# Attention heads' query and key rows copied from on-chip parts in place of a trip through memory, with the split into parts laid out anew

## The chip, the core and the metric

The kernel runs on one core of a Trainium2 chip. The metric is the device time of one execution in microseconds. The core has five engines with instruction streams of their own: PE (TensorE, matrix products), DVE (VectorE), ACT (ScalarE), POOL (GpSimd) and SP (SyncE, which here only issues DMAs). They meet through semaphores.

## The reference

The program is a chain of four attention-like layers and four feed-forward layers over one residual of 4 batches x 512 tokens x 128 channels. The change touches the first three attention layers (k = 0, 1, 2). Each does, with 16 heads of 8 channels:

```
xn = layernorm(x)
q, k, v = xn @ w_qkv.T            (+ bias in layer 1; rotary turn of q and k in layer 2)
s = (q @ k.T) * 8 ** -0.5 + position_bias[h]
y = softmax(s) @ v
y = y @ w_proj.T + b_proj
x = x + layernorm(y)
```

The feed-forward layers and the fourth mixing layer (a delta rule) are not changed.

## The kernel before

**Parts.** A product of f32 numbers is formed on PE from bf16 pieces. Each of q and k (128 channels on partitions, 2048 tokens along them) is split into a high, a middle and a low bf16 part: high = bf16(x), rest = x - high, middle = bf16(rest), low = rest - middle. A head's 8 channels then become 48 rows of a tile for q, of the parts (high, high, high, middle, middle, low), and 48 rows of a tile for k, of the parts (high, middle, low, high, middle, high), so that one product of depth 48 sums the six part products that matter. The tokens are halved: half w = 0, 1 (1024 tokens each, `HALF`) has its rows from partition 64 w on. The tiles are `qs[u]` and `ks[u]`, u = head mod 5 (`NBUF` = 5).

**qkv_stage** (L421) works in 8 steps i = 0..7 (`NI`): batch i // 2, q for even i and k for odd i, 512 tokens each. In layers 0 and 1: PE makes the product into `qk_ps` (L488); ACT copies it twice, as f32 into `qk` (L512, with the scale of q) and as bf16 into `parts` (L514); DVE subtracts to get `rest` (L538) and casts the middle part (L539); POOL subtracts to get the low part (L583); SP stores high and middle (L458) and low (L460) to the scratch tensors `q_scr`, `k_scr` in memory. `rest` has two buffers. In layer 2 (`rope`) q and k are turned first (L546, L549, L594), and ACT casts the high part from SBUF (L503). After the last product of each batch PE makes v, and DVE copies it (L559). Once the stores of a half have landed, ACT and SP issue the loads of head 0's rows (L522, L525, L463). POOL ends with the load of the first bias strip (L603).

**load_q, load_k** (L1009, L1017). The 48 rows of a half take three DMAs, of 24, 16 and 8 rows of 2 KB, each from a pattern over the scratch tensor that repeats or steps over the parts. A head takes 4 x 3 = 12 DMAs (`QK_DMAS`).

**attention_stage** (L617). Its SP block is a list in program order: loads of heads 1 and 2, then for each head h: wait until ACT has copied the head's row maxima (`max_copied`), issue two small DMAs that put them into three more rows of `qs` (L668), then the loads of head h + 3 (L676, while there is one), and after head 0 the load of the projection weights. PE works in steps s; a step makes two score tiles of head s // 8 (L732), whose row minima DVE takes (L850), and, 13 steps later (`MAX_LAG`), the transposed scores of the same rows (L740), for which the maxima's rows must have landed (L751). ACT then takes the exponential (L823), PE multiplies by v (L803). PE runs in program order: where step 13 waits for the maxima's rows of head 0 (L750, L751), later score tiles wait as well. All engines meet at the end of a block (a stage) before the next one begins.

Of the kernel before, what the change touches and what calls it, by code (L numbers as in the profile page):

```python
# [420 lines left out]
def qkv_stage(net, k, v, weights, buffers, line):  # L421

    nc, d = net.nc, net.d
    rope = k == 2
    biased = k == 1
    w_in, parts_out = net.sig("w_in"), [net.sig(f"parts{w}_out") for w in range(2)]
    qk_ready, qk_copied = net.sig("qk_ready"), net.sig("qk_copied")
    mid_ready, lo_ready, v_mm = net.sig("mid_ready"), net.sig("lo_ready"), net.sig("v_mm")
# [3 lines left out]
    with ExitStack() as ctx:  # L432
        w, n_in = weights.w, weights.loads
        qk = net.sb(ctx, f"qk{k}", [P, 2, B * S])
        parts = net.sb(ctx, f"parts{k}", [P, PARTS, 2, B * S], BF16)
        rest = net.sb(ctx, f"rest{k}", [P, 2, S])
        qk_ps = net.ps(ctx, f"qk_ps{k}", 4)
# [8 lines left out]
        block = ctx.enter_context(nc.Block())  # L446
        n_out = 2 * B
        q_scale = -float(HD) ** -0.5
        NI = 2 * B

        @block.sync
        def _(sp):
            for i in range(NI):
                ch = slice(i // 2 * S, (i // 2 + 1) * S)
                scr = (d["q_scr"], d["k_scr"])[i % 2].rearrange("n c t -> c n t")
                w = i // B
                sp.wait_ge(mid_ready.sem, mid_ready.at(i + 1))
# [14 lines left out]
        @block.tensor  # L472
        def _(pe):
            pe.wait_ge(w_in.sem, w_in.at(16 * n_in))
            def v_of(g):
                if g >= 2:
                    pe.wait_ge(v_ready.sem, v_ready.at(g - 1))
                for t in range(TB):
                    tt = g * TB + t
                    last = pe.matmul(v_ps[:, g % 2, t * P:(t + 1) * P], net.xnT[:, tt * P:(tt + 1) * P], w[:, 2, :],  # L480
                                     start=True, stop=True)
                last.then_inc(v_mm.sem, 1)

            for i in range(NI):
                ch = slice(i // 2 * S, (i // 2 + 1) * S)
                if i >= 4:
                    pe.wait_ge(qk_copied.sem, qk_copied.at(i - 3))
                pe.matmul(qk_ps[:, i % 4, :], w[:, i % 2, :], net.xnT[:, ch], start=True, stop=True).then_inc(qk_ready.sem, 1)  # L488
                if rope and i >= 1:
                    rotate(pe, i - 1)  # L490
                if i % 2:
                    v_of(i // 2)
            if rope:
                rotate(pe, NI - 1)

        @block.scalar
        def _(ac):
            ac.wait_ge(w_in.sem, w_in.at(16 * n_in))

            def high_part(i):  # L500
                ch = slice(i // 2 * S, (i // 2 + 1) * S)
                ac.wait_ge(turned.sem, turned.at(i + 1))
                ac.copy(parts[:, 0, i % 2, ch], qk[:, i % 2, ch]).then_inc(high_ready.sem, 1)  # L503

            if biased:
                net.act.link(ac, ac.mul(b_qk[:, 0:1], b_qk[:, 0:1], q_scale))
            for i in range(NI):
                ch = slice(i // 2 * S, (i // 2 + 1) * S)
                ac.wait_ge(qk_ready.sem, qk_ready.at(i + 1))
                bias = b_qk[:, i % 2:i % 2 + 1] if biased else 0.0  # L510
                scale = 1.0 if i % 2 else q_scale
# [9 lines left out]
            ac.wait_ge(parts_out[0].sem, parts_out[0].at(16 * n_out))
            buffers.load_q(ac, 0, 0)  # L522
            buffers.load_k(ac, 0, 0)
            ac.wait_ge(parts_out[1].sem, parts_out[1].at(16 * n_out))
            buffers.load_k(ac, 0, 1)  # L525

        @block.vector
        def _(ve):
            def split(i):

                ch = slice(i // 2 * S, (i // 2 + 1) * S)
                if rope:
                    ve.wait_ge(high_ready.sem, high_ready.at(i + 1))
                else:
                    ve.wait_ge(qk_copied.sem, qk_copied.at(i + 1))
                if i >= 2:
                    ve.wait_ge(lo_ready.sem, lo_ready.at(i - 1))
# [40 lines left out]
        @block.gpsimd  # L578
        def _(po):
            def low_part(i):  # L580
                ch = slice(i // 2 * S, (i // 2 + 1) * S)
                po.wait_ge(mid_ready.sem, mid_ready.at(i + 1))
                po.tensor_tensor(parts[:, 2, i % 2, ch], rest[:, i % 2, :], parts[:, 1, i % 2, ch],  # L583
                                 ALU.subtract).then_inc(lo_ready.sem, 1)
# [32 lines left out]
def attention_stage(net, k, v, ao, buffers, preload):  # L617
# [373 lines left out]
class AttentionBuffers:  # L991


    def __init__(self, net, ctx, k):
# [6 lines left out]
        self.flip = net.sb(ctx, f"flip{k}", [3 * W, W], BF16)  # L1001
        self.ident = net.sb(ctx, f"ident_bf{k}", [P, P], BF16)
        self.qk_in = [net.sig(f"qk{u}_in") for u in range(NBUF)]
        self.strip_in = [net.sig(f"strip{u}_in") for u in range(2)]
        self.parts_in = [net.sig(f"bias_parts{u}_in") for u in range(2)]
        self.ones_in, self.ones_made, self.flip_made = net.sig("ones_in"), net.sig("ones_made"), net.sig("flip_made")
        self.d = net.d

    def load_q(self, eng, h, w):  # L1009

        u, d = h % NBUF, self.d
        t = slice(w * HALF, (w + 1) * HALF)
        for r, part, copies in ((0, 0, 3), (3, 1, 2), (5, 2, 1)):
            eng.dma_start(self.qs[u][64 * w + r * HD:64 * w + (r + copies) * HD, :],
                          d["q_heads"][h, part, :, t].unsqueeze(0).broadcast_to([copies, HD, HALF])).then_inc(self.qk_in[u].sem, 16)

    def load_k(self, eng, h, w):  # L1017

        u, d = h % NBUF, self.d
        t = slice(w * HALF, (w + 1) * HALF)  # L1020
        for r, n_parts in ((0, 3), (3, 2), (5, 1)):
            eng.dma_start(self.ks[u][64 * w + r * HD:64 * w + (r + n_parts) * HD, :],
                          d["k_heads"][h, 0:n_parts, :, t]).then_inc(self.qk_in[u].sem, 16)

# [1987 lines left out]
```

## Time and profile before

| | us |
|---|---|
| median of 3 runs (lowest to highest) | 1590.35 (1590.19 to 1594.0) |
| the profiled execution, its own time | 1585.84 |
| its span in the trace | 1584.0 |
| PE busy | 1242.6 (78%) |
| DVE busy | 1066.0 (67%) |
| ACT busy | 786.1 (50%) |
| POOL busy | 383.4 (24%) |
| granted TensorE clock, mean | 0.862 |

The times are of three runs; the profile is one more execution, whose time is 4.5 us under the median, 2.0 us of its own time lying outside the span. Busy shares are averages over eight layers of different kinds and say little on one stage. The three attention layers that the change touches lie at about 8 to 300, 325 to 615 and 775 to 1070 us of the span.

### The profile page before, as it was taken

How to read it: one execution, taken by the hardware profiler on the slowest of the kernel's cores; microseconds unless marked ns; L12 is line 12 of the kernel's file. 1: busy time of each engine (PE TensorE's matmuls, PEld its weight loads, DVE VectorE, ACT ScalarE, POOL GpSimd, SP SyncE). 2: the span in 40 equal slices, each digit the busy share in tenths (PEclk: the TensorE clock that was granted, in tenths of full speed). 3: DMA queues.
4: the chain of work that ended last, by engine and by line, in shares of the span. 5: the costliest groups of instructions: out<-in, count | busy, mean ns of one | idle time of the engine just before them, and what ended most of it. 6: DMA issues, size and time to landing. Idle time of an engine off the chain costs nothing. (4 is left out here: it accounts for less than half of the span.)

```text
span 1584.0 us, 49016 instructions
## 1 busy us (share of the span) xinstructions
PE 1242.6 (78%) x19683; PEld 779.9 (49%) x19683; DVE 1066.0 (67%) x3488; ACT 786.1 (50%) x1377; POOL 383.4 (24%) x624
## 2 busy tenths in 40 slices
PE   4599999655999996999347999996496797559993
PEld 2044444440444444789221444454356784346993
DVE  5688887576788875335677888854464466665685
ACT  4156666651566666436422666666464355252233
POOL 2211111132111111535352111101114004015343
PEclk9599999865999998899675999997788697569996
DMA  3322221424222212021222222204222000031313
GB/s 94 120 78 78 80 80 40 126 62 126 78 79 81 81 39 117 29 82 37 85 96 89 82 83 83 80 13 32 19 108 55 3 0 2 1 135 39 92 33 90
DMA packets 81369, 108.08 MB, mean 68 GB/s; under 512 B 28922, under 2 KB 63418, under 8 KB 80032
## 3 DMA queue, kind: packets, MB, share of 16 engines
q1 hardware_dynamic: 59179, 62.02, 12.5%
q0 software_dynamic: 17744, 40.81, 9.3%
q10 hardware_dynamic: 4261, 2.72, 0.6%
q8 instruction: 124, 2.03, 0.5%
q14 instruction: 61, 0.50, 0.1%
HBM read 82.78 MB, written 24.71 MB: 68 GB/s over the span
## 5 line engine op out<-in xcount | busy, mean ns | idle before, releaser
L850 DVE CUSTOM_DVE_ANT_0 biased_scores<-scores_ps,bias_strip 128x512 f32<-128x512 f32 x768 | 498.6, 688 | 128.1 <-PE scores_ps L732 103.4
L823 ACT ACTIVATE probs_t<-scores_t_ps 128x1024 f32<-128x1024 f32 x384 | 392.8, 1023 | 173.4 <-PE scores_t_ps L784 173.1
L732 PE MATMUL scores_ps<-k_split,q_split 48*128 48x512 bf16 x768 | 282.7, 417 | 70.0 <-DMA q_split<-q_scr 55.1
L740 PE MATMUL scores_t_ps<-q_split,k_split 51*128 51x512 bf16 x768 | 252.0, 396 | 0.0
L803 PE MATMUL out_t_ps<-probs_t,v_head 128*32 128x128 f32 x6144 | 242.9, 274 | 0.1
L784 PE MATMUL scores_t_ps<-bias_rows,flip 96*32 96x512 bf16 (+14 forms) x3072 | 221.1, 360 | 0.0
L803 PEld LDWEIGHTS out_t_ps<-probs_t,v_head 128*32 128x32 f32 x6144 | 177.5, 110 | 49.7 <-issue 1.5
L732 PEld LDWEIGHTS scores_ps<-k_split,q_split 48*128 48x128 bf16 x768 | 67.3, 94 | 239.2 <-DVE neg_max L850 110.2
L261 POOL TENSOR_TENSOR x_res<-x_res,y_sub 128x512 f32<-128x512 f32 x32 | 40.9, 1277 | 248.8 <-ACT y_sub L236 248.8
L1035 POOL DMA_DIRECT2D bias_rows<-bias_parts_scr x48 | 33.3, 694 | 275.9 <-PE scores_t_ps L784 275.9
L784 PEld LDWEIGHTS scores_t_ps<-bias_rows,flip 96*32 96x32 bf16 x3072 | 46.6, 94 | 105.9 <-issue 105.9
L831 ACT CAST max_rows<-out_t_ps 64x128 bf16<-64x128 f32 x48 | 12.4, 259 | 164.5 <-PE out_t_ps L771 164.5
L1519 POOL DMA_INDIRECT pairs<-slot_result,slot_token x70 | 67.7, 967 | 98.0 <-DVE slot_result L1836 97.7
L1582 PE MATMUL moe_ps<-slot_x_t,expert_w 128*128 128x128 f32 (+1 forms) x486 | 80.2, 281 | 1.2 <-DVE slot_x_t L1821 1.2
L862 DVE STREAM_TRANSPOSE out_tok<-out_t_ps 128x256 f32<-128x256 f32 x96 | 42.8, 446 | 43.0 <-PE out_t_ps L803 43.0
L273 PE MATMUL xt_ps_a<-ident,y_sub 128*128 128x128 f32 x64 | 17.8, 433 | 66.2 <-ACT y_sub L236 62.2
L695 POOL CAST max_parts<-neg_max 128x16 bf16<-128x16 f32 x48 | 9.5, 197 | 243.1 <-DVE neg_max L850 243.1
L1582 PEld LDWEIGHTS moe_ps<-slot_x_t,expert_w 128*128 128x128 f32 (+1 forms) x486 | 66.9, 193 | 1.7 <-DVE slot_x_t L1821 1.7
L740 PEld LDWEIGHTS scores_t_ps<-q_split,k_split 51*128 51x128 bf16 x768 | 63.0, 93 | 7.7 <-issue 7.3
L850 DVE DVE_READ_ACCUMULATOR2_ANT neg_max<- 128x1 f32 x768 | 64.1, 83 | 0.0
L1513 POOL DMA_INDIRECT slots<-pair_rows,slot x56 | 54.2, 968 | 38.2 <-DVE pair_rows L1734 21.8
L1531 PE MATMUL moe_ps<-xnT,w_up 128*128 128x384 f32 (+4 forms) x208 | 61.3, 445 | 0.6 <-PEq L158 0.6
(340 smaller groups left out, 2184.4 us busy)
## 6 DMA issues: line engine op xcount, KB each, us to landing
bias_strip<-bias_scr POOLq DMA_DIRECT2D x48, 448.0 KB, 3.8
bias_rows<-bias_parts_scr POOLq DMA_DIRECT2D x48, 186.0 KB, 5.0
slots<-in_slot_fill SPq DMA_DIRECT2D x2, 2405.0 KB, 15.2
q_split<-q_scr SPq DMA_DIRECT2D x93, 48.0 KB
k_split<-k_scr SPq DMA_DIRECT2D x90, 48.0 KB
q_scr<-parts SPq DMA_DIRECT2D x12, 256.0 KB, 2.1
k_scr<-parts SPq DMA_DIRECT2D x12, 256.0 KB, 2.5
paths<-in_fir SPq DMA_DIRECT2D x3, 1024.0 KB, 7.0
```

What stands on the lines that cost most here:

```text
L261: po.tensor_tensor(net.x[:, tiles(g), :], net.x[:, tiles(g), :], net.y[:, tiles(g), :], ALU.add)\
L732: pe.matmul(s_ps[:, w, :], qs[u][rows, y * P:(y + 1) * P], ks[u][rows, y // TB * S:(y // TB + 1) * S], start=True, stop=True).then_inc(sco ...
L740: pe.matmul(st_ps[:, 2 * (g % 2) + w, :], ks[u][rows, y * P:(y + 1) * P], qs[u][rows, y // TB * S:(y // TB + 1) * S], start=True, stop=Fal ...
L784: last = pe.matmul(st_ps[a * W:(a + 1) * W, 2 * (g % 2) + w, n0:S], flip[:, :], bias_t[h % 2][:, o:o + S - n0], start=False, stop=True, sk ...
L803: last = pe.matmul(o_ps[t * W:(t + 1) * W, half, w * P:(w + 1) * P], vh[u][:, b * TB + kt, :], probs[:, half, kt, w, t * P:(t + 1) * P], s ...
L823: ac.activation(probs[:, j % 2, kt, :, :], st_ps[:, 2 * (g % 2):2 * (g % 2) + 2, :], ACT.Exp, scale=-1.0).then_inc(probs_made.sem, 1)
L850: ve.tensor_tensor_reduce(out=biased[:, w, :], in0=s_ps[:, w, :], in1=reversed_row(strip[u], last), scale=1.0, scalar=3e38, op0=ALU.add, o ...
L862: ve.transpose(out_tok[:, half, :, :].rearrange("p b c -> p (b c)"), o_ps[:, half, 0:2 * P]).then_inc(out_turned.sem, 1)
L1513: po.indirect_dma_start(slots[:, :], bass.IndirectOffsetOnAxis(ap=slot[:, j, t:t + 1], axis=0), rows[:, j, t, :], None).then_inc(dispatche ...
L1519: po.indirect_dma_start(pairs[:, :], bass.IndirectOffsetOnAxis(ap=token[:, i:i + 1], axis=0), res[:, i % 3, :], None).then_inc(returned[i ...
L1531: last = pe.matmul(dense_bank(n, j)[0:m, 0:n_tok], w.up[:, e, c:c + m], net.xnT[:, o:o + n_tok], start=True, stop=True)
L1582: last = pe.matmul(up_ps(i, q)[0:m, cols], stage[:, i % 2, c:c + m], xt[:, i % 2, :], start=True, stop=True)
```

## The change

The parts stay in SBUF for the whole layer, and a head's 48 rows are copied from there, in six DMAs of 8 rows each in place of three of 24, 16 and 8; nothing goes through memory. Head 0's q rows are issued by ACT, its k rows by SP, behind the low parts of their half. In layers 0 and 1 the f32 copy of q and k is gone: DVE forms the rest from PSUM directly with one instruction, ACT casts the middle part, and the factor of q is multiplied into the weights once, ahead of the products. `rest` has four buffers. The load of the first bias strip moves up in POOL's list.

```diff
         def _(sp):
-            for i in range(NI):
...
-                sp.dma_start(scr[:, 0:2, ch], parts[:, 0:2, i % 2, ch]).then_inc(parts_out[w].sem, 16)
-                sp.wait_ge(lo_ready.sem, lo_ready.at(i + 1))
-                sp.dma_start(scr[:, 2, ch], parts[:, 2, i % 2, ch]).then_inc(parts_out[w].sem, 16)
             for w in range(2):
-                sp.wait_ge(parts_out[w].sem, parts_out[w].at(16 * n_out))
-            buffers.load_q(sp, 0, 1)
+                sp.wait_ge(lo_ready.sem, lo_ready.at((w + 1) * B))
+                buffers.load_k(sp, 0, w)
...
         def _(pe):
             pe.wait_ge(w_in.sem, w_in.at(16 * n_in))
+            if not rope:
+                pe.wait_ge(q_scaled.sem, q_scaled.at(1))
...
-            if biased:
-                net.act.link(ac, ac.mul(b_qk[:, 0:1], b_qk[:, 0:1], q_scale))
+            def middle_part(i):
+                ch = slice(i // 2 * S, (i // 2 + 1) * S)
+                ac.wait_ge(rest_made.sem, rest_made.at(i + 1))
+                ac.copy(parts[:, 1, i % 2, ch], rest[:, i % 4, :]).then_inc(mid_ready.sem, 1)
+
+            if not rope:
+                if biased:
+                    ac.mul(b_qk[:, 0:1], b_qk[:, 0:1], q_scale)
+                ac.mul(w[:, 0, :], w[:, 0, :], q_scale).then_inc(q_scaled.sem, 1)
+                ac.wait_ge(q_scaled.sem, q_scaled.at(1))
...
-                ins = ac.activation(qk[:, i % 2, ch], qk_ps[:, i % 4, :], ACT.Identity, bias=bias, scale=scale)
-                if not rope:
-                    ins = ac.activation(parts[:, 0, i % 2, ch], qk_ps[:, i % 4, :], ACT.Identity, bias=bias, scale=scale)
...
+                else:
+                    bias = b_qk[:, i % 2:i % 2 + 1] if biased else 0.0
+                    ac.activation(parts[:, 0, i % 2, ch], qk_ps[:, i % 4, :], ACT.Identity, bias=bias).then_inc(qk_copied.sem, 1)
+                    if i >= 1:
+                        middle_part(i - 1)
...
-            ac.wait_ge(parts_out[0].sem, parts_out[0].at(16 * n_out))
-            buffers.load_q(ac, 0, 0)
-            buffers.load_k(ac, 0, 0)
-            ac.wait_ge(parts_out[1].sem, parts_out[1].at(16 * n_out))
-            buffers.load_k(ac, 0, 1)
+            for half in range(2):
+                ac.wait_ge(lo_ready.sem, lo_ready.at((half + 1) * B))
+                buffers.load_q(ac, 0, half)
...
-                net.dve.link(ve, ve.tensor_tensor(rest[:, i % 2, :], qk[:, i % 2, ch], parts[:, 0, i % 2, ch], ALU.subtract))
-                ve.tensor_copy(parts[:, 1, i % 2, ch], rest[:, i % 2, :]).then_inc(mid_ready.sem, 1)
+                    ve.scalar_tensor_tensor(out=rest[:, i % 4, :], in0=qk_ps[:, i % 4, :], scalar=bias, in1=high,
+                                            op0=ALU.add, op1=ALU.subtract).then_inc(rest_made.sem, 1)
...
             for i in range(NI):
+                if i == 1:
+                    po.wait_ge(line.line_out.sem, line.line_out.at(16 * 4))
+                    buffers.load_strip(po, 0)
...
-    QK_DMAS = 12
+    QK_DMAS = 24
...
+    def load_rows(self, eng, tile, which, pieces, h, w):
+
+        t = slice(w * HALF, (w + 1) * HALF)
+        for r, part in enumerate(pieces):
+            eng.dma_start(tile[64 * w + r * HD:64 * w + (r + 1) * HD, :],
+                          self.parts[h * HD:(h + 1) * HD, part, which, t]).then_inc(self.qk_in[h % NBUF].sem, 16)
+
     def load_q(self, eng, h, w):
...
+        self.load_rows(eng, self.qs[h % NBUF], 0, (0, 0, 0, 1, 1, 2), h, w)
```

**SP where the attention stage of layer 0 begins, before** (up to the first of the two maxima DMAs; in between the pattern of six rows repeats):

```order
L1014 DMA q_split_1<-q_scr 24x1x1024
L1014 DMA q_split_1<-q_scr 16x1x1024
L1014 DMA q_split_1<-q_scr 8x1024
L1022 DMA k_split<-k_scr 24x1x1024
L1022 DMA k_split<-k_scr 16x1x1024
L1022 DMA k_split<-k_scr 8x1024
```

**The same place, now** (the loads of heads 1 and 2, then head 0's maxima):

```order
L1027 DMA q_split_1<-parts 8x1024 x6
L1027 DMA k_split<-parts 8x1024 x6
L1027 DMA q_split_1<-parts 8x1024 x6
L1027 DMA k_split<-parts 8x1024 x6
L1027 DMA q_split_2<-parts 8x1024 x6
L1027 DMA k_split<-parts 8x1024 x6
L1027 DMA q_split_2<-parts 8x1024 x6
L1027 DMA k_split<-parts 8x1024 x6
L681 DMA q_split_0<-max_rows_0 3x8x128 x2
```

Ahead of the first maxima DMA stood 24 loads, and now stand 48, all of 8 rows; behind it, per head, 12 and 24.

**ACT at the end of the qkv stage of layer 0, before** (its last copies and its DMAs of head 0):

```order
L512 ACTIVATE qk<-qk_ps 128x512
L514 ACTIVATE parts<-qk_ps 128x512
L1014 DMA q_split_0<-q_scr 24x1x1024
L1014 DMA q_split_0<-q_scr 16x1x1024
L1014 DMA q_split_0<-q_scr 8x1024
L1022 DMA k_split<-k_scr 24x1x1024
L1022 DMA k_split<-k_scr 16x1x1024
L1022 DMA k_split<-k_scr 8x1024
```

**The same place, now:**

```order
L523 ACTIVATE parts<-qk_ps 128x512
L506 CAST parts<-rest 128x512 x2
L1027 DMA q_split_0<-parts 8x1024 x12
```

ACT had two copies for each step and has two still, the second of them now behind DVE; its 9 DMAs have become 12.

## Rows read from the trace of the kernel before

**Rows 1.** The page, part 5, costliest groups: busy and mean, idle before, releaser.

```profile
L732 PE MATMUL scores_ps<-k_split,q_split 48*128 48x512 bf16 x768 | 282.7, 417 | 70.0 <-DMA q_split<-q_scr 55.1
```

**Rows 2.** Busy time by stretches: us, PE, PEld, DVE, ACT, POOL, PEclk, DMA share, GB/s.

```profile
44.40:53.10 8.70, 0.00 (x0) 0.00 (x0) 0.00 (x0) 0.00 (x0) 3.49 (x6) 0.50 0.58 167
53.10:71.70 18.60, 15.24 (x28) 2.68 (x29) 16.58 (x51) 1.54 (x2) 2.78 (x14) 0.50 0.32 93
```

**Rows 3.** Timeline of SP, layer 0: start, duration, line, count.

```profile
44.06 0.32 SPq L460 DMA_DIRECT2D k_scr<-parts  x1
46.69 4.58 SPq L1014 DMA_DIRECT2D q_split<-q_scr  x6
...
52.72 1.55 SPq L1022 DMA_DIRECT2D k_split<-k_scr  x1
...
54.31 1.82 SPq L1014 DMA_DIRECT2D q_split<-q_scr  x3
...
67.78 1.54 SPq L668 DMA_DIRECT2D q_split<-max_rows  x2
```

**Rows 4.** Timeline of PE, layer 0: first score tile, first transposed scores.

```profile
53.13 0.61 PE L732 MATMUL scores_ps<-k_split,q_split 48*128 48x512 bf16 x2 [16.79 <-DMA q_split<-q_scr]
...
71.71 0.60 PE L740 MATMUL scores_t_ps<-q_split,k_split 51*128 51x512 bf16 x1
```

**Rows 5.** DMA issues by line, size, median us from issue to landing.

```profile
q_scr<-parts SPq DMA_DIRECT2D x12, 256.0 KB, 2.1
```

**Rows 6.** Groups by line from 23 to 46 us: busy, mean ns, idle before.

```profile
L583 POOL TENSOR_TENSOR parts<-rest,parts 128x512 bf16<-128x512 f32 x8 | 10.4, 1298 | 11.3 <-DVE parts L539 11.3
L514 ACT ACTIVATE parts<-qk_ps 128x512 bf16<-128x512 f32 x8 | 4.8, 600 | 0.0
```

**Rows 7.** Timelines of ACT and DVE: last copy of layer 0; cast, PSUM operand in layer 2.

```profile
35.12 0.60 ACT L512 ACTIVATE qk<-qk_ps 128x512 f32<-128x512 f32 x1
...
797.84 0.61 ACT L503 CAST parts<-qk 128x512 bf16<-128x512 f32 x1
...
795.67 0.69 DVE L546 TENSOR_TENSOR rot_s<-rot_ps,cos_sin 128x512 f32<-128x512 f32 x1 [5.14 <-PE rot_ps L470]
```

**Rows 8.** Timeline of SP, single DMAs: 24 rows; 8 rows; 8 rows after a gap.

```profile
83.59 0.70 SPq L1014 DMA_DIRECT2D q_split<-q_scr  x1
...
86.91 0.43 SPq L1022 DMA_DIRECT2D k_split<-k_scr  x1
...
76.87 0.27 SPq L1022 DMA_DIRECT2D k_split<-k_scr  x1
```

**Rows 9.** Timeline of SP, 128 rows behind 8, and 32 rows behind 32.

```profile
77.19 0.37 SPq L925 DMA_DIRECT2D w_proj<-in_w_proj  x1
...
8.97 0.42 SPq L366 DMA_DIRECT2D rel_table<-in_rel_table  x1
```

**Rows 10.** Timeline of ACT's own issues: a DMA of 8 rows.

```profile
41.59 0.50 ACTq L1022 DMA_DIRECT2D k_split<-k_scr  x1
```

**Rows 11.** Timeline of SP, heads in the steady state: layer 0, then layer 2.

```profile
110.87 1.49 SPq L668 DMA_DIRECT2D q_split<-max_rows  x2
...
124.63 1.49 SPq L668 DMA_DIRECT2D q_split<-max_rows  x2
...
905.54 1.49 SPq L668 DMA_DIRECT2D q_split<-max_rows  x2
...
918.69 1.49 SPq L668 DMA_DIRECT2D q_split<-max_rows  x2
```

**Rows 12.** Timelines, layers 1 and 2: last copy or low store, first transposed scores.

```profile
355.45 0.70 ACT L514 ACTIVATE parts<-qk_ps,b_qk 128x512 bf16<-128x512 f32 x1
...
389.66 0.61 PE L740 MATMUL scores_t_ps<-q_split,k_split 51*128 51x512 bf16 x1
...
827.28 0.32 SPq L460 DMA_DIRECT2D k_scr<-parts  x1
...
856.17 0.60 PE L740 MATMUL scores_t_ps<-q_split,k_split 51*128 51x512 bf16 x1
```

More of the change, by code:

```diff
@@ L425, in qkv_stage @@
     biased = k == 1
-    w_in, parts_out = net.sig("w_in"), [net.sig(f"parts{w}_out") for w in range(2)]
+    w_in = net.sig("w_in")
+    rest_made, q_scaled = net.sig("rest_made"), net.sig("q_scaled")
     qk_ready, qk_copied = net.sig("qk_ready"), net.sig("qk_copied")
@@ L433, in qkv_stage @@
         w, n_in = weights.w, weights.loads
-        qk = net.sb(ctx, f"qk{k}", [P, 2, B * S])
-        parts = net.sb(ctx, f"parts{k}", [P, PARTS, 2, B * S], BF16)
-        rest = net.sb(ctx, f"rest{k}", [P, 2, S])
+        if rope:
+            qk = net.sb(ctx, f"qk{k}", [P, 2, B * S])
+        parts = buffers.parts
+        rest = net.sb(ctx, f"rest{k}", [P, 4, S])
         qk_ps = net.ps(ctx, f"qk_ps{k}", 4)
@@ L486, in _ @@
                 if i >= 4:
-                    pe.wait_ge(qk_copied.sem, qk_copied.at(i - 3))
+                    if rope:
+                        pe.wait_ge(qk_copied.sem, qk_copied.at(i - 3))
+                    else:
+                        pe.wait_ge(rest_made.sem, rest_made.at(i - 3))
                 pe.matmul(qk_ps[:, i % 4, :], w[:, i % 2, :], net.xnT[:, ch], start=True, stop=True).then_inc(qk_ready.sem, 1)
@@ L509, in _ @@
                 ac.wait_ge(qk_ready.sem, qk_ready.at(i + 1))
-                bias = b_qk[:, i % 2:i % 2 + 1] if biased else 0.0
-                scale = 1.0 if i % 2 else q_scale
-                ins = ac.activation(qk[:, i % 2, ch], qk_ps[:, i % 4, :], ACT.Identity, bias=bias, scale=scale)
-                if not rope:
-                    ins = ac.activation(parts[:, 0, i % 2, ch], qk_ps[:, i % 4, :], ACT.Identity, bias=bias, scale=scale)
-                ins.then_inc(qk_copied.sem, 1)
-                if rope and i >= 2:
-                    high_part(i - 2)
+                if rope:
+                    ac.activation(qk[:, i % 2, ch], qk_ps[:, i % 4, :], ACT.Identity,
+                                  scale=1.0 if i % 2 else q_scale).then_inc(qk_copied.sem, 1)
+                    if i >= 2:
+                        high_part(i - 2)
+                else:
+                    bias = b_qk[:, i % 2:i % 2 + 1] if biased else 0.0
+                    ac.activation(parts[:, 0, i % 2, ch], qk_ps[:, i % 4, :], ACT.Identity, bias=bias).then_inc(qk_copied.sem, 1)
+                    if i >= 1:
+                        middle_part(i - 1)
             if rope:
@@ L520, in _ @@
                 high_part(NI - 1)
[L521 to L525 removed]
+            else:
+                middle_part(NI - 1)
+            for half in range(2):
+                ac.wait_ge(lo_ready.sem, lo_ready.at((half + 1) * B))
+                buffers.load_q(ac, 0, half)
         @block.vector
@@ L531, in split @@
                 ch = slice(i // 2 * S, (i // 2 + 1) * S)
+                if i >= 4:
+                    ve.wait_ge(lo_ready.sem, lo_ready.at(i - 3))
+                high = parts[:, 0, i % 2, ch]
                 if rope:
                     ve.wait_ge(high_ready.sem, high_ready.at(i + 1))
+                    net.dve.link(ve, ve.tensor_tensor(rest[:, i % 4, :], qk[:, i % 2, ch], high, ALU.subtract))
+                    ve.tensor_copy(parts[:, 1, i % 2, ch], rest[:, i % 4, :]).then_inc(mid_ready.sem, 1)
                 else:
                     ve.wait_ge(qk_copied.sem, qk_copied.at(i + 1))
-                if i >= 2:
-                    ve.wait_ge(lo_ready.sem, lo_ready.at(i - 1))
-                net.dve.link(ve, ve.tensor_tensor(rest[:, i % 2, :], qk[:, i % 2, ch], parts[:, 0, i % 2, ch], ALU.subtract))
-                ve.tensor_copy(parts[:, 1, i % 2, ch], rest[:, i % 2, :]).then_inc(mid_ready.sem, 1)
+                    bias = b_qk[:, i % 2:i % 2 + 1] if biased else 0.0
+                    ve.scalar_tensor_tensor(out=rest[:, i % 4, :], in0=qk_ps[:, i % 4, :], scalar=bias, in1=high,
+                                            op0=ALU.add, op1=ALU.subtract).then_inc(rest_made.sem, 1)
             def turn(i):
@@ L582, in low_part @@
                 po.wait_ge(mid_ready.sem, mid_ready.at(i + 1))
-                po.tensor_tensor(parts[:, 2, i % 2, ch], rest[:, i % 2, :], parts[:, 1, i % 2, ch],
+                po.tensor_tensor(parts[:, 2, i % 2, ch], rest[:, i % 4, :], parts[:, 1, i % 2, ch],
                                  ALU.subtract).then_inc(lo_ready.sem, 1)
@@ L601, in _ @@
                 low_part(NI - 1)
-            po.wait_ge(line.line_out.sem, line.line_out.at(16 * 4))
-            buffers.load_strip(po, 0)
     w_in.close(16 * n_in)
-    for w in range(2):
-        parts_out[w].close(16 * n_out)
+    rest_made.close(0 if rope else NI)
+    q_scaled.close(0 if rope else 1)
     for s in (qk_ready, qk_copied, mid_ready, lo_ready):
@@ L1002, in __init__ @@
         self.ident = net.sb(ctx, f"ident_bf{k}", [P, P], BF16)
+        self.parts = net.sb(ctx, f"parts{k}", [P, PARTS, 2, B * S], BF16)
         self.qk_in = [net.sig(f"qk{u}_in") for u in range(NBUF)]
@@ L1007, in __init__ @@
         self.d = net.d
-    def load_q(self, eng, h, w):
[L1011 to L1015, printed above, removed]
-    def load_k(self, eng, h, w):
[L1019 to L1023, printed above, removed]
+    def load_rows(self, eng, tile, which, pieces, h, w):
[3 more added lines that the diff above has]
+                          self.parts[h * HD:(h + 1) * HD, part, which, t]).then_inc(self.qk_in[h % NBUF].sem, 16)
+    def load_q(self, eng, h, w):
+        self.load_rows(eng, self.qs[h % NBUF], 0, (0, 0, 0, 1, 1, 2), h, w)
+    def load_k(self, eng, h, w):
+        self.load_rows(eng, self.ks[h % NBUF], 1, (0, 1, 2, 0, 1, 0), h, w)
     def load_strip(self, eng, h):
@@ L2939 @@
     d["out"] = nc.dram_tensor("out_x", (B * S, C), F32, kind="ExternalOutput").ap()
-    for n in ("q", "k"):
-        scr = nc.dram_tensor(n + "_scr", (PARTS, C, B * S), BF16).ap()
-        d[n + "_scr"] = scr
-        d[n + "_heads"] = scr.rearrange("n (h e) t -> h n e t", h=H)
     for k in (1, 3):
```

5 lines of the change are left out of this document (removed).

## The prediction

> **What bounds the kernel now.** I read the page's costliest groups first. PE's score products wait 55.1 us in all for the q rows from memory [rows 1], and the one of layer 0 is 16.79 us of it [rows 4]: PE stands still from the end of the qkv stage to its first score tile. The timelines of layer 0 show what fills that wait: the last low part is stored at 44.06, the loads behind the stores begin at 46.69 [rows 3], and the first score tile comes at 53.13 [rows 4]. The stretch from 44.4 to 53.1 holds no work of PE, DVE or ACT [rows 2]. This is what the change aims at.
>
> But the first score tile is not what the rest of the layer hangs on. The transposed scores are. They begin at 71.71, 13 steps later [rows 4], and need head 0's maxima, whose two DMAs SP issues at 67.78 [rows 3]. Landing takes 2.1 us from an issue [rows 5], and the second is issued 0.77 us behind the first, so the maxima are there 2.9 us after SP starts on them: 70.7, one us ahead of need. From 71.71 on, the layer runs at its steady pace, a head in 13.76 us in layer 0 (110.87 to 124.63) and 13.15 us in layer 2 (905.54 to 918.69) [rows 11]. So **the layer moves with the start of the transposed scores**, call it T, and T is the later of two things: the first score tile plus 18.6 us (53.13 to 71.71 [rows 4]), and the start of SP's maxima DMAs plus 2.9 us. Before, the first decides. The change pulls the first tile forward, and puts 48 DMAs in place of 24 ahead of the maxima in SP's list. The clock is granted at 0.50 in the wait and over the 13 steps [rows 2], with half the speed; I let that move along unchanged.
>
> **The cost of one issue** is what everything turns on. SP's row of a 24-row DMA is 0.70 us, that of an 8-row DMA behind a 16-row one 0.43 us [rows 8]; three DMAs of 24, 16 and 8 rows take 1.82 us with their gaps [rows 3], which leaves about 0.04 us for a gap. The new list is 8-row DMAs behind each other, of SBUF instead of memory, and has no row before. Bounds: above, 0.43 as it stands. Below, 0.27, the row of an 8-row DMA that followed a gap and not another DMA [rows 8]; what stands ahead thus matters. How much an 8-row predecessor costs is read from a third pair: a load behind an 8-row DMA took 0.37, a load behind one of its own kind 0.42 [rows 9], so 0.05 less. I take 0.43 - 0.05 = 0.38, with the gap **0.42 us an issue**, and keep 0.475 (0.43) and 0.32 (0.27) as the ends. For ACT, whose 8-row row is 0.50 [rows 10], I take 0.45 and a gap, 0.49, with ends 0.54 and 0.35.
>
> The Trainium skill ("Perfetto Trace Analysis", section "DMA Instruction — HWDGE (DVE, Sync)") lets a DMA's row run from its satisfied wait through its own lock, descriptor generation and extra semaphore increments. By that rule 0.43 would belong to the DMA itself and not to its predecessor, and the sum would be that of the first rival; the row of 0.27 speaks against it, as the same DMA.
>
> **The change in layer 0, part by part.**
> - *Product of the scale into the weights*: PE waits for one ACT instruction on 128x128 at the stage's start, 0.3 us and a semaphore, bounded by 0 and by a 512-wide one, 0.60 [rows 6]. +0.4.
> - *f32 copy gone, middle part on ACT*: ACT has two instructions of 0.60 a step as before [rows 6, 7]. DVE keeps one, with a PSUM operand, 0.69 [rows 7], bounded by ACT's 0.60 and by 0.9, as much above, and no longer the pair that kept it behind POOL. The last copy began at 35.12 [rows 7]; with +0.4, then high 0.60, rest 0.69, middle 0.61 and their semaphores, ACT is free at 37.5. POOL's eight low parts of 1.3 us [rows 6] and the strip load (moved up, so seven low parts are behind it; taken as 0.8, twice SP's 0.43) end at about 39.2, against 44.06 for the last store. POOL is next after ACT and is hidden behind ACT's issues.
> - *Stores and their landing gone*: 44.06 to 46.69, nothing stands there now.
> - *Head 0*: SP issues the k rows of half 1 from 39.2 and is done at 41.7. ACT issues 12 q DMAs from 37.5: 12 x 0.49 = 5.9, done at 43.4. That ends the stage. Block change 0.5: SP and POOL go on at 43.9; q rows land at 43.4 - 0.45 + 2.1 = 45.1, and scoring starts there, **8.0 us earlier** than 53.13.
> - *The queue*: 48 x 0.42 = 20.2, and 0.7 for stalls such as the 1.55 us issue while strips are loaded [rows 3] (bounded by 0 and 1.1 a layer): SP reaches the maxima at 64.8, though they have been ready since 45.1 + 14.65 (53.13 to 67.78) = 59.7. T = 64.8 + 2.9 = 67.7, where scoring would have allowed 63.7. **-4.0 us**: half of what is won is given back in SP's list.
>
> **Layer 1.** The last high part ended at 355.45 + 0.70 [rows 12]; one ACT instruction less ahead of it and +0.5 for scaling bias and weights cancel. Rest and middle: free at 357.5. +5.9, +0.5, +20.9, +2.9: T = 387.7 against 389.66 [rows 12], **-2.0**.
>
> **Layer 2** keeps its turning work; what DVE and POOL do there is unchanged but for more buffers, which I cost at nothing, since each step there is DVE and POOL in turn. The last low part is ready at 827.28 [rows 12]; 6 ACT issues 2.9, +0.5, +20.9, +2.9: T = 854.5 against 856.17, **-1.7**.
>
> **Steady state.** A head needs 24 x 0.42 + 1.54 = 11.6 us of SP, within 13.15 [rows 11], where it was 9. Nothing. DMAs that copy 16 KB on chip move the same bytes into the tiles as before and read no memory; costed at nothing, as the maxima DMAs, 24 short rows on chip, take 0.77 each, near the 0.70 of 24 rows from memory [rows 3, 8].
>
> **Sum.** -4.0 - 2.0 - 1.7 = -7.7, so 1585.84 - 7.7 = 1578.1 for an execution like the profiled one. That one is 4.5 us under the median; against the median it is 1590.35 - 7.7, about **1582.5**, or -0.5%. About 0.3%, 4.8 us, is what a measurement of this kernel can tell from no change.
>
> **Rivals.**
> 1. *The queue gives all of it back.* The issue costs 0.43 in a row of its like, with ACT at 0.50. Layer 0: ACT done at 44.0, SP 44.5 + 22.8 + 0.7, T = 70.9, -0.8; layers 1 and 2 both +1.2. Together +1.6: **1592**. For it: the row of the same shape. Against it: rows 8 and 9 on what stands ahead. 0.27.
> 2. *SP becomes the bound of every head (slower).* Copies from SBUF, two waiting issuers or stalls behind strip loads bring the mean issue to 0.50, as ACT's rows have it [rows 10]. A head then takes SP 24 x 0.543 + 1.54 = 14.6 us, against 13.76 and 13.15; 12 heads a layer: 12 x 0.8 x 2 + 12 x 1.4 = 36, and the starts 3 x 48 x 0.068 = 10 on top of rival 1: about +47, **1637**. It decides from 24 x + 1.54 = 13.15 on, x = 0.484, an issue of 0.44: only 0.01 above the row of the same shape. Against: in rows of three the steady pace of 1.82 us leaves no room for such an issue [rows 3], and the first head's slack of one us is not counted. 0.21.
> 3. *Cheap issues, scoring decides.* At 0.27 an issue, ACT 0.31, SP is at the maxima as they are ready, T = first tile + 18.6: layer 0 43.5 + 18.6 = 62.1, -9.6; layer 1 -7.6; layer 2 -6.4. -23.6: **1566.7**. 0.13.
>
> **How the numbers follow.** My forecast has 0.39; its own spread reaches to -4, so 0.05 of it counts as no change, as does 0.26 of rival 1. Faster: 0.34 + 0.13 = 0.47. Same: 0.31. Slower: rival 2 and 0.01 of rival 1, 0.22. The range takes in rival 3 to 1565 and the milder half of rival 2 to 1612; what is left out is the worse part of rival 2 and a tail below. With faster and slower both held, the likeliest case has its own range of 1577 to 1587.
>
> **What will show it.** Right: the first score tile 8 us earlier in layer 0 and 4 to 6 in layers 1 and 2; SP's rows of 8-row DMAs near 0.38; no gap ahead of the first maxima DMAs in SP's timeline, and PE waiting about 4 us for max_rows ahead of its first transposed scores; SP waiting some 2 us a head in the steady state. Wrong: heads farther apart than 13.8 us, with SP issuing without a gap (rival 2), or PE with no wait for max_rows (rival 3). The forecast falls with the issue's price: 0.01 us on it moves the sum by 1.4 us.

## The result and the profile after

| | before | changed |
|---|---|---|
| median (lowest to highest), us | 1590.27 (1588.3 to 1594.0) | 1801.24 (1799.7 to 1806.75) |
| ratio to before, 95% interval | | 1.1333 (1.1312 to 1.1354) |
| span of the profiled execution, us | 1584.0 | 1797.9 |
| granted TensorE clock, mean | 0.862 | 0.822 |

The change makes the kernel 13% slower, 211 us, where -0.5% was forecast.

The page of the changed kernel, part 5, has another releaser ahead of PE's score products than [rows 1], with nearly three times the wait (columns as there):

```profile
L745 PE MATMUL scores_ps<-k_split,q_split 48*128 48x512 bf16 x768 | 299.9, 451 | 220.0 <-DMA q_split<-max_rows 147.1
```

Most of the wait is no longer for q's rows from memory (55.1 us before) but for the maxima's, which SP issues. The q rows of each layer's first head, now copied on chip, still cost PE 40.6 us in three waits, and the k rows of the second head 19.2 us in three. The timeline of PE in layer 0 shows the first score tile and the first transposed scores, against 53.13 and 71.71 in [rows 4]:

```profile
48.09 0.61 PE L745 MATMUL scores_ps<-k_split,q_split 48*128 48x512 bf16 x2 [11.04 <-DMA q_split<-parts]
...
83.68 0.58 PE L745 MATMUL scores_ps<-k_split,q_split 48*128 48x512 bf16 x1 [11.08 <-DMA q_split<-max_rows]
83.69 0.60 PE L753 MATMUL scores_t_ps<-q_split,k_split 51*128 51x512 bf16 x1
```

The first score tile came 5.0 us earlier, as was the aim; the transposed scores 12.0 us later, with PE idle for 11.08 us until the maxima's DMAs landed. The timeline of SP, with the first maxima DMAs, a head in the steady state of layer 0 and one of layer 2 (start, duration, line, count):

```profile
80.80 1.57 SPq L681 DMA_DIRECT2D q_split<-max_rows  x2
...
100.99 1.57 SPq L681 DMA_DIRECT2D q_split<-max_rows  x2
102.60 4.08 SPq L1027 DMA_DIRECT2D q_split<-parts  x6
106.72 3.96 SPq L1027 DMA_DIRECT2D k_split<-parts  x6
110.72 3.96 SPq L1027 DMA_DIRECT2D q_split<-parts  x6
114.72 3.96 SPq L1027 DMA_DIRECT2D k_split<-parts  x6
118.73 1.54 SPq L681 DMA_DIRECT2D q_split<-max_rows  x2
...
153.49 0.62 SPq L1027 DMA_DIRECT2D k_split<-parts  x1
...
163.88 4.77 SPq L1027 DMA_DIRECT2D q_split<-parts  x6
...
1108.93 1.54 SPq L681 DMA_DIRECT2D q_split<-max_rows  x2
...
1126.64 1.54 SPq L681 DMA_DIRECT2D q_split<-max_rows  x2
```

Read the starts against the durations: 102.60 + 4.08 = 106.68, and the next row starts at 106.72. SP issues without a pause from one head's maxima to the next. Six copies take 3.96 us, so one takes 0.62 (the single row) and its gap 0.04; 24 of them and the maxima make 17.7 us a head (100.99 to 118.73, 1108.93 to 1126.64), against 13.76 and 13.15 in [rows 11]. Where SP had to wait for the maxima before, it now finds them waiting: its waits for ACT's copy of the maxima fall from 248.9 us in 48 waits to 64.4 us in 6, all in the last two heads of a layer, for which nothing is left to load. Issues that take longer add a little more (163.88: six in 4.77 us and not 3.96).

The granted clock fell too, from 1.00 to 0.89 between 120 and 200 us, where PE now pauses in every head. It does not set the pace: six copies take SP 3.96 us at a granted clock of 0.50 (at 56 us) as well.

So the loss adds up. These are the rows of PE in which the last head's transposed scores of layer 0 begin, before and now:

```profile
278.49 0.39 PE L740 MATMUL scores_t_ps<-q_split,k_split 51*128 51x512 bf16 x2
...
344.67 0.39 PE L753 MATMUL scores_t_ps<-q_split,k_split 51*128 51x512 bf16 x2
```

The heads lose (344.67 - 83.69) - (278.49 - 71.71) = 54.2 us there, and by the same rows 55.9 in layer 1 and 63.0 in layer 2, together 173. The starts of the three layers, each counted from the end of the attention layer ahead of it, lose 12.0, 12.5 and 12.5, together 37. That is 210 of the span's 213.9 us; the other 4 lie behind the third layer, where the two programs are the same.

### The profile page after: what moved, and what is told of

It is laid out like the page before. It is cut to its first block and busy times, and to the rows that moved or that the text cites. A ratio compares the mean times of both kernels' runs of the same rounds, so it can differ in the third digit from the quotient of the medians.

```text
span 1797.9 us, 49523 instructions
## 1 busy us (share of the span) xinstructions
PE 1301.0 (72%) x19683; PEld 793.7 (44%) x19683; DVE 1052.7 (59%) x3472; ACT 786.6 (44%) x1379; POOL 380.2 (21%) x624
## 5 line engine op out<-in xcount | busy, mean ns | idle before, releaser
L745 PE MATMUL scores_ps<-k_split,q_split 48*128 48x512 bf16 x768 | 299.9, 451 | 220.0 <-DMA q_split<-max_rows 147.1
L753 PE MATMUL scores_t_ps<-q_split,k_split 51*128 51x512 bf16 x768 | 270.3, 429 | 0.0
L816 PE MATMUL out_t_ps<-probs_t,v_head 128*32 128x128 f32 x6144 | 264.2, 291 | 0.1
L797 PE MATMUL scores_t_ps<-bias_rows,flip 96*32 96x512 bf16 (+14 forms) x3072 | 241.0, 388 | 0.0
L745 PEld LDWEIGHTS scores_ps<-k_split,q_split 48*128 48x128 bf16 x768 | 62.4, 96 | 382.2 <-DMA q_split<-max_rows 124.6
L816 PEld LDWEIGHTS out_t_ps<-probs_t,v_head 128*32 128x32 f32 x6144 | 193.8, 118 | 62.5 <-issue 18.5
L753 PEld LDWEIGHTS scores_t_ps<-q_split,k_split 51*128 51x128 bf16 x768 | 57.7, 95 | 7.7 <-issue 7.3
## 6 DMA issues: line engine op xcount, KB each, us to landing
w_up<-in_w_up SPq DMA_DIRECT2D x1, 2816.0 KB, 11.6
```

The lines of the kernel that those rows point to most:

```text
L745: pe.matmul(s_ps[:, w, :], qs[u][rows, y * P:(y + 1) * P], ks[u][rows, y // TB * S:(y // TB + 1) * S], start=True, stop=True).then_inc(sco ...
L753: pe.matmul(st_ps[:, 2 * (g % 2) + w, :], ks[u][rows, y * P:(y + 1) * P], qs[u][rows, y // TB * S:(y // TB + 1) * S], start=True, stop=Fal ...
L797: last = pe.matmul(st_ps[a * W:(a + 1) * W, 2 * (g % 2) + w, n0:S], flip[:, :], bias_t[h % 2][:, o:o + S - n0], start=False, stop=True, sk ...
L816: last = pe.matmul(o_ps[t * W:(t + 1) * W, half, w * P:(w + 1) * P], vh[u][:, b * TB + kt, :], probs[:, half, kt, w, t * P:(t + 1) * P], s ...
```

## The experiments

### Which part of the change: forming the parts alone

qkv_only keeps the new forming of the parts; each part is then stored to q_scr and k_scr, and loaded as before, in 12 loads a head:

```diff
-                sp.wait_ge(lo_ready.sem, lo_ready.at((w + 1) * B))
-                buffers.load_k(sp, 0, w)
...
-    QK_DMAS = 24
+    QK_DMAS = 12
```

> The changed kernel with the path through memory put back (stores to the scratch tensors, 12 loads a head from there); what stays of the change is the forming of the parts: the scale in the weights, the rest from PSUM, the middle part on ACT, four rest buffers, the first strip load moved up. If SP's list is the whole of the loss, nothing of it is left, and the parts' stage ends about 4 us earlier in layers 0 and 1 and as before in layer 2: 1578 to 1586 us, against about 1590. If a part of the loss lay in the new forming of the parts, the time is above 1590.

Measured: 1580.87 us, ratio to before 0.9946 (0.9925 to 0.9967). The new forming of the parts is a gain of 0.5%, as expected; the transposed scores of layer 0 begin at 68.10, 3.6 us earlier. By layers it came otherwise than expected: counted from the end of the layer ahead, those of layer 1 begin 0.2 us later, where about 4 us earlier was expected, and those of layer 2 begin 1.7 us earlier, where nothing was. The loss is in the copies.

### Number or source: 24 loads a head from memory

mem8 is the kernel before with its loads cut into 8 rows:

```diff
-        for r, part, copies in ((0, 0, 3), (3, 1, 2), (5, 2, 1)):
...
+        for r, part in enumerate((0, 0, 0, 1, 1, 2)):
+            eng.dma_start(self.qs[u][64 * w + r * HD:64 * w + (r + 1) * HD, :],
+                          d["q_heads"][h, part, :, t]).then_inc(self.qk_in[u].sem, 16)
-    QK_DMAS = 12
+    QK_DMAS = 24
```

> The kernel before, with each head's rows still read from the scratch tensors in memory, but in 24 DMAs of 8 rows in place of 12 of 24, 16 and 8. The traces: on-chip 8-row copies took SP 0.625 us each in the changed kernel, where an 8-row load from memory behind a 16-row one took 0.43 in the kernel before. Theory S (the on-chip source makes the issue long): rows of 0.38 to 0.43 us here, 24 x 0.46 + 1.5 = 12.5 us of SP a head, inside 13.76 and 13.15; only the start of each layer moves, by +1 to +4 us; in all 1590 to 1605 us. Theory N (any 8-row DMA behind another of its kind costs 0.62, memory or not): 24 x 0.67 + 1.6 = 17.7 us a head, SP without a gap, about 1800 us.

Measured: 1583.39 us, ratio 0.9962 (0.9948 to 0.9976). The timeline of its SP, a head in layer 0:

```profile
110.03 1.47 SPq L668 DMA_DIRECT2D q_split<-max_rows  x2
111.54 2.13 SPq L1014 DMA_DIRECT2D q_split<-q_scr  x6
113.72 1.99 SPq L1022 DMA_DIRECT2D k_split<-k_scr  x6
...
123.80 1.47 SPq L668 DMA_DIRECT2D q_split<-max_rows  x2
```

Six loads in 1.99 us: 0.295 an issue, half the 0.625 of the same 8 rows copied on chip, and below the bottom of what I had expected here (0.38). 24 such loads take 8.3 us of SP a head (111.54 to 119.89), hardly more than the 12 larger ones took before (7.4 us, four times the 1.82 of [rows 3] and the gaps), so the number of DMAs by itself is not the fault. Theory N falls. The size of the time was off too: it is faster than before and not slower, and the start of a layer gains as well (the transposed scores of layer 0 begin at 70.98, 0.7 us earlier).

mem24_new is qkv_only with the 24 loads of mem8, so of the change the source alone is undone:

```diff
-    QK_DMAS = 12
+    QK_DMAS = 24
```

> The changed kernel with its source alone undone: parts are stored to the scratch tensors again, and a head's 24 DMAs of 8 rows read them from there; the new forming of the parts stays. Each issue should take 0.295 us, as in mem8, and a head 24 x 0.34 + 1.5 = 9.7 us of SP: no bound. The gains of mem8 (0.4%) and of qkv_only (0.5%) should add: 1572 to 1580 us. If 24 DMAs a head are slow in themselves in this layout, near 1800.

Measured: 1578.29 us, ratio 0.9934 (0.9911 to 0.9956), as expected. Against the changed kernel's 1801.24 it differs by where the 24 DMAs a head read from, by the stores that this needs, and by which engine issues which of head 0's rows. On-chip rows cost 223 us more than a detour through memory.

### The price of one issue by itself

probe is rows12 (below) with ten groups of 12 DMAs ahead of the first layer, each group alone; its trace is of a single run. The fourth group reads:

```diff
+            for j in range(N):
+                sp.dma_start(pb[64:72, j * 1024:(j + 1) * 1024], pa[0:8, :]).then_inc(sem.sem, 16)
+            wait()
```

> rows12 with a block put in ahead of the first layer, in which SP issues ten groups of 12 DMAs, each group alone and waited for: 128 rows of 2 KB on chip to memory; 8 rows on chip to memory; 8 rows memory to on chip; 8 rows on chip to on chip; the same with 64-byte rows; 16 rows on chip to on chip; 128 rows the same; 8 rows memory to memory; 128 rows memory to on chip; 24 rows on chip to on chip. Seen so far, in rows of their like: 8 rows from memory 0.295 us, 8 rows between two places on chip 0.625, 128 rows on chip to memory 0.32 when alone. Theory S1 (source on chip is what costs): 8 rows to memory take 0.6 as well. Theory S2 (both ends on chip cost): 8 rows to memory near 0.3, 8, 16, 24 and 128 rows on chip to on chip all 0.62 to 0.7, whatever the row's length. Theory S3 (bytes moved hold up the issue): the 64-byte rows fall to 0.3.

The timeline of its SP (probe_a, probe_b lie on chip, probe_scr in memory; the groups in the order of the text above):

```profile
18.87 7.22 SPq L171 DMA_DIRECT2D probe_scr<-probe_a  x12
28.46 4.03 SPq L174 DMA_DIRECT2D probe_scr<-probe_a  x12
33.68 3.98 SPq L177 DMA_DIRECT2D probe_b<-probe_scr  x12
39.03 8.16 SPq L180 DMA_DIRECT2D probe_b<-probe_a  x12
48.54 7.96 SPq L183 DMA_DIRECT2D probe_b<-probe_a  x12
57.54 7.83 SPq L186 DMA_DIRECT2D probe_b<-probe_a  x12
66.78 7.71 SPq L189 DMA_DIRECT2D probe_b<-probe_a  x12
76.70 7.61 SPq L192 DMA_DIRECT2D probe_scr<-probe_scr  x12
85.66 6.25 SPq L195 DMA_DIRECT2D probe_b<-probe_scr  x12
97.79 9.16 SPq L198 DMA_DIRECT2D probe_b<-probe_a  x12
```

A twelfth of a row, less 0.04 for the gap, is one issue. Eight rows across, from chip to memory or back: 0.30 and 0.29. Eight rows with both ends on chip: 0.64, and the same, 0.62, with rows of 64 bytes in place of 2 KB. Eight rows from memory to memory: 0.59. 16, 128 and 24 rows on chip: 0.61, 0.60 and 0.72. S1 falls (the source on chip costs nothing when the other end is memory) and so does S3 (bytes do not matter). S2 holds for 8 rows and was too narrow: it is both ends on the same side, chip or memory, that doubles the issue of 8 rows. It is no rule for every shape: across, 128 rows took 0.56 a DMA to memory and 0.48 from memory.

### Which queue: half of the copies on POOL

k_pool keeps the 24 on-chip copies and lets POOL issue the k rows from head 1 on:

```diff
-                    buffers.load_k(sp, h, w)
...
+                if h + 3 < H:
+                    wait_for(po, st_ready, (h - 1) * U)
+                    for w in range(2):
+                        buffers.load_k(po, h + 3, w)
```

> The changed kernel, its 24 on-chip copies a head kept, but from head 1 on the k rows are issued by POOL (which is idle for some 80% of the span) and count on semaphores of their own; SP keeps the q rows and the maxima. If SP's list alone is the bound: SP needs 12 x 0.67 + 1.6 = 9.6 us a head, POOL about as much, the pace is 13.8 and 13.1 us again and the time lies between 1565 and 1590 us. If the copies themselves (their number, or moving rows on chip) are the bound, the pace stays near 17.7 us and the time near 1800 us. In between if POOL's own chain (split of the maxima, strips) is now late: up to 1620 us.

Measured: 1586.27 us, ratio 0.9983 (0.9968 to 0.9999). SP's timeline, with 12 copies a head and a pause again before the maxima:

```profile
137.75 8.70 SPq L1037 DMA_DIRECT2D q_split<-parts  x12
149.95 1.54 SPq L680 DMA_DIRECT2D q_split<-max_rows  x2
151.54 8.08 SPq L1037 DMA_DIRECT2D q_split<-parts  x12
163.72 1.54 SPq L680 DMA_DIRECT2D q_split<-max_rows  x2
```

The pace is 13.77 us. The same copies, half of them moved off one queue, cost nothing a head; neither the DMA engines nor the tiles were the bound, the list of one issuer was. At the start little is won: the first score tile comes 4.6 us earlier than before the change, the transposed scores 1.0 us (70.73), as 24 copies of q rows still stand ahead of the maxima.

### The start or every head: the maxima first

max_first is the changed kernel with the loads of head 2 behind the first maxima DMAs, so that 24 copies and not 48 stand ahead of them:

```diff
             load_qk(1)
-            load_qk(2)
             for h in range(H):
                 load_max(h)
+                if h == 0:
+                    load_qk(2)
```

> The changed kernel with SP's first maxima DMAs ahead of the loads of head 2, so that 24 loads stand ahead of them, not 48. The prediction had the loss at the start of a layer, at these 24 more DMAs: by that theory the transposed scores begin 12 to 16 us earlier in each layer, and the time falls by 35 to 45 us, to about 1760. If every head is bound by SP's list, the start moves by as much, but the last head waits for the same number of issues as before: the time stays within 8 us of the changed kernel's 1801 us.

Measured: 1812.82 us, ratio to before 1.1399 (1.1374 to 1.1425); against the changed kernel's 1.1333 it is slower. The transposed scores of layer 0 begin at 73.78, 9.9 us earlier, less than the 12 to 16 expected, and nothing of it is kept, as the theory of a list that bounds every head has it. But the time went up by 11.6 us, out of the 8 that I had allowed. The timelines of PE and SP tell why:

```profile
66.57 0.61 PE L746 MATMUL scores_ps<-k_split,q_split 48*128 48x512 bf16 x2 [6.92 <-DMA k_split<-parts]
```

```profile
61.23 3.96 SPq L1028 DMA_DIRECT2D k_split<-parts  x6
69.85 1.56 SPq L681 DMA_DIRECT2D q_split<-max_rows  x2
```

In PE's list the products that transpose head 0's maxima stand behind the first score tiles of head 1, and these wait 6.92 us for head 1's k rows. In the changed kernel they wait 6.46 us, but there the loads of head 2 hold the maxima longer still. So the maxima are not ready sooner. SP is done with head 1 at 65.19 and waits until 69.85 for them. On the issuer that bounds the layer these 4.7 us are lost, in each of the three layers, together 14.0 us; the two spans differ by 14.3 (1812.2 - 1797.9). The sums agree and the parts do not quite: the layers, each counted by itself, take 8.3, 2.8 and 6.1 us more, and the rest of the program 2.8 us less; what scatters them is not shown.

### How many issues: 12, 16, 20

rows12 orders the 48 rows by channel and then part, alike for q and k, so that the order of the sum on PE changes and nothing else. Then 8 on-chip channels x 3 parts go to 24 rows that follow each other, in one DMA:

```diff
+        for r, part, copies in ((0, 0, 3), (3, 1, 2), (5, 2, 1)):
+            src = self.parts[h * HD:(h + 1) * HD, part, 0, t]
+            if copies > 1:
+                src = src.unsqueeze(1).broadcast_to([HD, copies, HALF])
...
-    QK_DMAS = 24
+    QK_DMAS = 12
```

> The changed kernel with the rows of a head ordered by channel and then by part, the same order for q and k, so that one DMA takes three (or two) parts of the 8 on-chip channels into 24 (or 16) rows: 12 DMAs a head again, nothing through memory. If the number of DMAs in SP's list is what made the change slow: at 0.65 to 0.9 us an issue 8.3 to 11.3 us of SP a head with the maxima's 1.5, so SP is no bound, the head's pace is 13.76 and 13.15 again, and the earlier first score tile is kept: transposed scores 3 to 8 us earlier a layer than in the kernel before, 1568 to 1582 us in all. If bytes copied between two places on chip were the cost (DMA engines, not issues), the pace stays above 17 us a head and the time near 1800.

Measured: **1570.10 us, ratio 0.9880 (0.9847 to 0.9912)**, the fastest of all, ahead of both kernels of the change. Its timelines, SP in the steady state, then PE at its first score tile and its first transposed scores:

```profile
103.93 1.55 SPq L681 DMA_DIRECT2D q_split<-max_rows  x2
105.52 2.21 SPq L1030 DMA_DIRECT2D q_split<-parts  x3
...
112.03 2.08 SPq L1037 DMA_DIRECT2D k_split<-parts  x3
117.70 1.55 SPq L681 DMA_DIRECT2D q_split<-max_rows  x2
```

```profile
46.68 0.61 PE L745 MATMUL scores_ps<-k_split,q_split 48*128 48x512 bf16 x2 [9.27 <-DMA q_split<-parts]
...
65.25 0.58 PE L745 MATMUL scores_ps<-k_split,q_split 48*128 48x512 bf16 x1 [0.27 <-DVE neg_max L863]
65.26 0.61 PE L753 MATMUL scores_t_ps<-q_split,k_split 51*128 51x512 bf16 x1
```

Three copies of 24, 16 and 8 rows take 2.08 us, with two gaps of 0.04 in it 0.67 each, against 0.62 where all have 8: twice the rows on the mean cost 7% more. SP pauses 3.6 us a head, and ahead of the first transposed scores PE waits for DVE, not for the maxima. The list is close behind: SP starts on the first maxima DMAs at 62.27, and with the 2.9 us until they land that makes 65.2, 0.1 us ahead of need.

rows16 and rows20 cut its 24-row copies, and then its 16-row ones as well, in two, by channels; the bytes stay:

```diff
+        cuts = 2 if n in (3,) else 1
+        m = HD // cuts
...
-    QK_DMAS = 12
+    QK_DMAS = 16
```

```diff
-        cuts = 2 if n in (3,) else 1
+        cuts = 2 if n in (3, 2) else 1
...
-    QK_DMAS = 16
+    QK_DMAS = 20
```

> rows12 with each 24-row copy cut in two of 12 rows (4 channels each): 16 DMAs a head, the same bytes. The theory that SP's list bounds a head, at 0.6 to 0.72 us a row and 0.043 a gap, gives 16 x 0.70 + 1.55 = 12.8 us a head (11.9 to 13.8): just inside the pace of 13.76 and 13.14. The pace stays, and so does the time: 1570 to 1580 us, ratio to rows12 within 0.6%. A theory in which each DMA costs something of its own anywhere gives a rise in proportion, a third of the way to rows20.

> rows12 with the 24-row and the 16-row copies cut in two: 20 DMAs a head, the same bytes. SP needs 20 x 0.69 + 1.55 = 15.4 us a head (14.4 to 15.9), over 13.76 and 13.14: the heads come at that pace, 1.6 us later each in layers 0 and 1 and 2.3 in layer 2, over 12 to 13 heads a layer: +65 to +75 us against rows12, and +5 to +15 at the starts: 1630 to 1665 us. If the number of DMAs did not matter and something else of the changed kernel did, the time stays near rows12's 1570.

Measured: rows16 1594.4 us, ratio 1.0036 (1.0023 to 1.0049); rows20 1688.62 us, ratio 1.0643 (1.0614 to 1.0672). Both are slower than I expected, rows16 by 14 us, rows20 by 24. The timelines of PE and SP in rows16:

```profile
71.53 0.58 PE L745 MATMUL scores_ps<-k_split,q_split 48*128 48x512 bf16 x1 [5.72 <-DMA q_split<-max_rows]
71.54 0.60 PE L753 MATMUL scores_t_ps<-q_split,k_split 51*128 51x512 bf16 x1
```

```profile
121.01 2.77 SPq L1037 DMA_DIRECT2D k_split<-parts  x4
124.64 1.54 SPq L681 DMA_DIRECT2D q_split<-max_rows  x2
```

The pace is as foreseen: 13.8 us a head, with 0.9 us of pause left (123.78 to 124.64); in layer 2 the pauses are down to 0.25 us and less. What I left out there is the start, where 32 issues stand ahead of the first maxima and PE waits 5.72 us for them: 71.54 against rows12's 65.26. The three starts lose 6.3, 7.9 and 7.5 us, 21.7 of the 23.2 us between the two spans. In rows20 the timeline of SP shows no pause:

```profile
109.65 1.54 SPq L681 DMA_DIRECT2D q_split<-max_rows  x2
111.24 3.50 SPq L1037 DMA_DIRECT2D q_split<-parts  x5
114.78 3.40 SPq L1037 DMA_DIRECT2D k_split<-parts  x5
118.23 3.40 SPq L1037 DMA_DIRECT2D q_split<-parts  x5
121.67 3.40 SPq L1037 DMA_DIRECT2D k_split<-parts  x5
125.11 1.55 SPq L681 DMA_DIRECT2D q_split<-max_rows  x2
```

The pace is 15.46 us, as worked out (15.5). Against rows12 the heads lose 22.9, 23.4 and 32.0 us in the three layers, together 78, a little over the 65 to 75 expected; the starts lose 14.0, 12.5 and 11.9, together 38 of the 118 us between the two spans, where I had expected 5 to 15.

rows16 is thus the case that rival 1 of the prediction had described: the first tile is won (45.82 against 53.13 in layer 0), and the list ahead of the maxima gives all of it back. Against the kernel before, the transposed scores begin 0.2 us earlier in layer 0, and 1.8 and 2.6 us later in layers 1 and 2, counted from the end of the layer ahead.

## Why the prediction was wrong

**What bounds the kernel: held, with one term short.** T, the start of the transposed scores, is where a layer's time hangs; it is the later of scoring plus 18.6 us and the start of the maxima plus 2.9 us. In the changed kernel 80.80 + 2.9 = 83.7, and 83.69 was measured. In rows12 46.68 + 18.6 = 65.3, and 65.26 was measured. What the prediction left out is that the maxima also wait for head 1's rows. In the changed kernel this decides nothing; in max_first it set the start: SP could issue the maxima DMAs at 69.85, not at 48.52 + 14.65 = 63.2.

**The step that failed: the cost of one issue.** I took 0.38 us, with ends of 0.27 and 0.43; it was 0.625, outside both. The row of the same shape and queue (0.43 [rows 8]) reads memory; the change's rows are copied on chip. I named the difference ("of SBUF instead of memory") and then built both ends from rows that read memory. The only rows with both ends on chip that I used were the maxima's, 0.77 each [rows 3], and I used them for the statement that on-chip copies cost nothing more, because their 24 short rows resembled 24 rows from memory. They should have been the upper end: 0.77 an issue gives 24 x 0.81 + 1.54 = 21 us a head. And the trace of the kernel before has a closer row, which I overlooked: in the fourth mixing layer SP copies 16 blocks between two on-chip tiles, one behind the other (the group, then one of its DMAs):

```profile
1211.45 12.47 SPq L2278 DMA_DIRECT2D paths<-filtered  x16
1213.54 0.64 SPq L2278 DMA_DIRECT2D paths<-filtered  x1
```

14 of the 16 take 0.62 to 0.70 us, two 1.2 and 1.6. At 0.64 and a gap a head needs 24 x 0.68 + 1.54 = 17.9 us of SP, and 17.7 was measured. Either row, the one of the maxima or this one, would have made rival 2 the case to fear.

What I did with predecessors was right in direction for memory and too timid (0.295 in mem8 against my 0.38), and it rested on two loads that differ in shape as well, of 128 and of 32 rows [rows 9]. An 8-row load costs 0.43 behind a 16-row one, 0.295 behind its like, so the 0.43 was partly its predecessor's. The rule quoted from the Trainium skill ("Perfetto Trace Analysis", section "DMA Instruction — HWDGE (DVE, Sync)"), taken as giving the whole row to the DMA itself, does not fit these two numbers; the lock of the generator that it names can be where the predecessor shows, but no run here separates it.

**The forecast of layer 0.** The parts' stage went as worked out: ACT free at 37.8 (37.5 forecast), the last low part at 39.9 (39.2). ACT's 12 issues then took 8.9 us and not 5.9, so SP went on at 47.5 and not 43.9:

```profile
37.77 8.93 ACTq L1027 DMA_DIRECT2D q_split<-parts  x12
...
47.47 4.83 SPq L1027 DMA_DIRECT2D q_split<-parts  x6
```

48 issues took 33.3 us and not 20.9: 80.8, and T = 83.7. With 0.625 us and its gap in place of the forecast's prices, the same sum gives 37.5 + 8.0 + 0.5 + 32.1 + 0.7 + 2.9 = 81.7. So of the 16 us between the forecast's -4.0 and the measured +12.0, 14 are the price of the issue; most of the other 2 are single issues that took longer, such as the first of ACT's (1.32 us).

**Steady state: costed at nothing, and it was 173 of 210 us.** The test that I wrote, 24 x + 1.54 against 13.15, was the right one, with its threshold at x = 0.484; x was 0.668. Rival 2 was the case that came, at 0.21, and its mechanism, place and threshold held: SP issues without a gap, heads 17.7 us apart. Its price was set at 0.50 an issue, so its 1637 stops 164 us short, and the range of 1612 with it.

**Bytes and engines: held.** On-chip copies as such hurt nothing (k_pool, rows12).

**Rivals 1 and 3** did not come. Rival 1's case, a queue that gives all of it back, is that of rows16. Rival 3's, a start set by scoring, is that of rows12, by fewer issues and not by cheap ones (0.67 each): T is first tile plus 18.6 there, and the three starts come 17.4 us earlier in all, where rival 3 had 23.6.

## What to carry to other kernels

Before a set of DMAs is made more and smaller, count the issues of one queue in one period of the loop, and price one by a row whose two ends lie where the new ones lie, from whatever part of the program has one; a row of equal shape with another end is no bound. If the queue then has less slack than the period, change the layout so that one DMA covers more rows (here an order of rows by channel, with which the kernel was the fastest), or use a second queue, and only then order the list. Count the issues ahead of the first period as well: in rows16 and rows20 they cost what the count per head did not show. Once the bound lay in a queue, an earlier start bought by the order of its list gained nothing here (max_first).

## What the runs showed that was not expected

An issue of 8 rows took SP 0.295 us between chip and memory, in either direction, and 0.59 to 0.64 with both ends on chip or both in memory; on chip, rows of 64 bytes took as long as rows of 2 KB. On chip it hardly grew with rows: 0.63 for 12 rows (rows16), 0.61 for 16, 0.72 for 24 in equal rows, 0.60 for 128. Why two ends on the same side double it is open; the runs show only that neither bytes nor the source alone do. POOL issued the same 8-row copies at 0.50 us each (k_pool). And 24 small loads from memory were no dearer in time than 12 larger ones of the same bytes: mem8 is 0.4% faster than the kernel before.
